# Eight places for turned queries, own memory for the last tiles, weight casts in other blocks, and expert rows added to the output by the DMA

### Which function is being tuned?

```python
x = x + attention(layernorm(x), w_qkv, b_qkv, w_out, b_out)   # x: 4 x 4096 x 1024, 16 heads of 64, causal, rotary
h = layernorm(x)
probs = softmax(h @ router_w)                                  # 8 experts
w, idx = top_k(probs, 2); w = w / sum(w)
x = x + sum over the two chosen experts of w * (silu(h @ gate) * (h @ up)) @ down   # hidden size 2816
```

### What does the change do?

Four things. (a) Turned queries get eight places, in memory that only the last chunk of stage 1 needs. (b) Tiles 14 and 15 get residual and normalised rows of their own (memory of a finished chunk, and of the attention probabilities), their residual rows are loaded during stage 3, and the four last tiles share one run of the rstd steps after the eight projections. (c) Casts: 66 in stage 1, 120 in stage 3, 45 in stage 4, now six each in blocks 1, 2, 3, 6, 7, 10, 11 and three in block 14. (d) The residual rows are stored straight to `out`; each block adds its weighted rows, now float32, to `out` by an indirect DMA with addition, rows of unfilled places going to 128 spare rows behind the output. `y_s`, the gathers, the VectorE additions and the stores after the last block are gone.

```diff
-CAST1 = 70
+LATE = {1: 6, 2: 6, 3: 6, 6: 6, 7: 6, 10: 6, 11: 6, 14: 3}
+CAST1 = 66
-    out_d = nc.dram_tensor("out", [2048, D], F32, kind="ExternalOutput")
+    out_d = nc.dram_tensor("out", [2048 + 128, D], F32, kind="ExternalOutput")
...
-            qst = [EA(nc.sbuf_tensor(f"qst{i}", [128, 512], BF16)) for i in range(2)]
+            qst = [kT_sb[:, i, SQ:SQ + 512] for i in range(8)]
...
-                        if m >= 2:
-                            e.wait_ge(q_out[m % 2], 16 * (m // 2))
-                        e.activation(qst[m % 2][:, :], ropeP[r % 2][:, :], AF.Copy).then_inc(rope_ev, 1)
+                        if c > 0:
+                            e.wait_ge(q_out[ft], 16 * c)
+                        e.activation(qst[ft], ropeP[r % 2][:, :], AF.Copy).then_inc(rope_ev, 1)
...
+            xr = [xq[:, D:2 * D], EC(nc.sbuf_tensor("xr1", [128, D], F32))[:, :]] * 7
+            xr += [ao[1][:, 4 * i:4 * i + 4, :].rearrange("p a q -> p (a q)").bitcast(F32) for i in range(2)]
+            hx = [EC(nc.sbuf_tensor(f"hx{i}", [128, D], BF16))[:, :] for i in range(2)] * 7
+            hx += [p_sb[:, i, :, :].rearrange("p a q -> p (a q)") for i in range(2)]
...
+                    if g in FREE_AT:
+                        e.wait_ge(t_mm, NSTEP * 2 + 14)
+                        load_x(e, 14)
+                        load_x(e, 15)
...
-                e.dma_start(x2_s[t * 128:(t + 1) * 128, :], xr[q % 2]).then_inc(x2_out[q % 2], 16)
+                e.dma_start(out_d[t * 128:(t + 1) * 128, :], xr[q]).then_inc(x2_out[place_of(q)], 16)
...
-                for s in range(4):
+                for s in range(8):
                     last_step(s)
                     if s % 2 == 1:
-                        norm2(12 + s // 2, NSTEP * 3 + s + 1)
-                for s in range(4, NSTEP - 1):
+                        measure(12 + s // 2, NSTEP * 3 + s + 1)
+                scale_of(0, 3, 15)
+                for i in range(4):
+                    norm2(12 + i)
+                for s in range(8, NSTEP - 1):
                     last_step(s)
-                    if s == 9:
-                        norm2(14, NSTEP * 3 + 6)
-                    if s == 12:
-                        norm2(15, NSTEP * 3 + 8)
...
-            y_sb = [ED(nc.sbuf_tensor(f"y_sb{i}", [128, D], BF16)) for i in range(2)]
+            y_sb = [ED(nc.sbuf_tensor(f"y_sb{i}", [128, D], F32)) for i in range(2)]
...
+                def add_rows(b):
+                    e.wait_ge(y_ev, 2 * b + 2)
+                    if b == 0:
+                        e.wait_ge(ido_rdy, 3)
+                    else:
+                        e.wait_ge(y_out[(b - 1) % 2], 16 * ((b - 1) // 2 + 1))
+                    e.indirect_dma_start(out_d[:, :], bass.IndirectOffsetOnAxis(ap=ido[:, b:b + 1], axis=0),
+                                         y_sb[b % 2][:, :], None, compute_op=ALU.add).then_inc(y_out[b % 2], 16)
...
+                        if s == 3 and b >= 2:
+                            add_rows(b - 2)
                         if s == 4 and b + 1 < NB:
                             gather_rows(b + 1)
-                        if s in ((0, 2, 4, 6, 8, 10) if b <= 4 else (2, 5, 8)) and n_cast < NP:
+                        if s % 2 == 0 and s // 2 < LATE.get(b, 0):
                             cast_pieces(e, n_cast, n_cast + 1)
                             n_cast += 1
+                add_rows(NB - 2)
+                add_rows(NB - 1)
...
-                e.wait_ge(x2t_in, 16 * OT)
-                for ti in range(OT):
-                    e.wait_ge(yg_in[ti], 32)
-                    for w in range(2):
-                        e.tensor_add(x2t[ti], x2t[ti], yg[2 * ti + w]).then_inc(o_sum, 1)
-                        e.wait_ge(o_sum, 2 * ti + w + 1)
```

More of the change, by code:

```diff
@@ L215, in build_program @@
             u_mm, u_done, rope_mm, rope_ev = sem("u_mm"), sem("u_done"), sem("rope_mm"), sem("rope_ev")
-            q_out = [sem("q_out0"), sem("q_out1")]
+            q_out = [sem(f"q_out{i}") for i in range(8)]
             NU = [24 if c < 4 else 16 for c in range(NCH)]
@@ L253, in sync1 @@
                 e.wait_ge(qz0, 3)
-                e.wait_ge(q_out[0], 256)
-                e.wait_ge(q_out[1], 256)
+                for i in range(8):
+                    e.wait_ge(q_out[i], 64)
                 for x in range(4):
@@ L336, in take_lnT @@
                     e.wait_ge(tr_done, n + 1)
+                    if n == 4 * (NCH - 1):
+                        for i in range(8):
+                            e.wait_ge(q_out[i], 64)
                     e.activation(kT_sb[:, :, (c + 1) * 512 + t * 128:(c + 1) * 512 + (t + 1) * 128],
@@ L463, in build_program @@
             onesf = v_sb[:, NT * VT:NT * VT + 128]
[L464 to L469, removed]
+            bst2 = EC(nc.sbuf_tensor("bst2", [128, 4, 12], F32))
+            mv2 = EC(nc.sbuf_tensor("mv2", [128, 4, 2], F32))
+            nvv2 = EC(nc.sbuf_tensor("nvv2", [128, 4], F32))
+            nhi2 = EC(nc.sbuf_tensor("nhi2", [128, 4], I32))
+            rstd2 = EC(nc.sbuf_tensor("rstd2", [128, 4], F32))
+            nuu2 = EC(nc.sbuf_tensor("nuu2", [128, 4], F32))
             top_v = EC(nc.sbuf_tensor("top_v", [128, 4, 8], F32))
@@ L492, in build_program @@
             av_ev, rc_done, bc_mm, ao_done = sem("av_ev"), sem("rc_done"), sem("bc_mm"), sem("ao_done")
-            xr_in = [sem("xr_in0"), sem("xr_in1")]
-            x2_out = [sem("x2_out0"), sem("x2_out1")]
-            h_out = [sem("h_out0"), sem("h_out1")]
+            xr_in = [sem(f"xr_in{i}") for i in range(4)]
+            x2_out = [sem(f"x2_out{i}") for i in range(4)]
+            h_out = [sem(f"h_out{i}") for i in range(4)]
             bo_in, bo_rdy = sem("bo_in"), sem("bo_rdy")
@@ L537, in build_program @@
                         STEP_AT[g] = (k, s)
-                        g += 2
+                        g += 6 if k < 2 and s in (6, 11) else 2
                 g = window(g)
@@ L550, in build_program @@
             assert len(LOAD_AT) == NX - 4
+            FREE_AT = [max(g for g, (k, s) in STEP_AT.items() if k == 2 and s in P_AT) + 2]
             def first_col(j, kp):
@@ L558, in turned, with place_of @@
                 return NSTEP * k + ((10, 13, 16, 19)[i] if k == 3 else (6, 11, 16, 19)[i])
+            def place_of(q):
+                return q % 2 if q < 14 else q - 12
             def tile_of(q):
@@ L577, in sync3 @@
                         store_tile(e, NORM2_AT[g - 6])
-                    if g - 18 in NORM2_AT and NORM2_AT[g - 18] + 2 < OT:
-                        load_x(e, NORM2_AT[g - 18] + 2)
+                    if g - 10 in NORM2_AT and NORM2_AT[g - 10] + 2 < 14:
+                        load_x(e, NORM2_AT[g - 10] + 2)
+                    if g in FREE_AT:
+                        e.wait_ge(t_mm, NSTEP * 2 + 14)
+                        load_x(e, 14)
+                        load_x(e, 15)
                     if g - 3 in PLACE_AT:
@@ L808, in residual, with measure @@
                     slot, oc = 4 * k + u // 2, u % 2
-                    x = xr[slot % 2]
+                    x = xr[slot]
                     if oc == 0:
-                        e.wait_ge(xr_in[slot % 2], 16 * (slot // 2 + 1))
+                        e.wait_ge(xr_in[place_of(slot)], 16 * (slot // 2 + 1) if slot < 14 else 16)
                     e.wait_ge(t_mm, n)
                     e.tensor_add(x[:, oc * 512:(oc + 1) * 512], bank, x[:, oc * 512:(oc + 1) * 512]).then_inc(t_free, 1)
-                def norm2(slot, n):
-                    x = xr[slot % 2]
+                def measure(slot, n):
+                    x = xr[slot]
@@ L817, in norm2 @@
                     e.wait_ge(t_free, n)
-                    e.wait_ge(v_own, own[0])
[L819 to L825, removed]
@@ L826, in norm2, with scale_of @@
-                    e.wait_ge(v_own, own[0])
-                    if slot >= 2:
+                    if slot < 13:
+                        e.wait_ge(v_own, own[0])
+                    e.bn_stats(bst2[:, slot % 4, 0:6], x[:, 0:512])
+                    e.bn_stats(bst2[:, slot % 4, 6:12], x[:, 512:1024]).then_inc(bn_done, 1)
+                def scale_of(a, b, slot):
+                    e.wait_ge(bn_done, slot + 1)
+                    if slot > b - a:
+                        e.wait_ge(ln2_rdy, slot - (b - a))
+                    for i in range(a, b + 1):
+                        ins = e.bn_aggr(mv2[:, i, :], bst2[:, i, :])
+                    ins.then_inc(v_own, 1)
+                    own[0] = rstd_steps(e, v_own, own[0] + 1, mv2[:, a:b + 1, 1], nvv2[:, a:b + 1], nhi2[:, a:b + 1],
+                                        rstd2[:, a:b + 1], nuu2[:, a:b + 1])
+                    e.wait_ge(v_own, own[0])
@@ L828, in norm2 @@
+                def norm2(slot):
+                    i = slot % 4
+                    if slot >= 14:
+                        e.wait_ge(av_mm, NG)
+                    elif slot >= 2:
                         e.wait_ge(t_mm, turned(slot - 2))
```

(31 more changed lines are left out.)

45 lines of the change are left out of this document (12 added, 33 removed).

### What did one profiled run look like?

How to read it: one execution, slowest core, us unless ns; L and a number is a source line. 1 busy time by engine, 2 the same in 40 slices (tenths; PEclk the granted TensorE clock), 3 DMA queues, 4 the chain that set the end, 5 groups by cost and what they waited for, 6 DMA issues and landing times.

```text
span 2709.4 us, 40434 instructions; the slowest of 8 cores (2639.2 to 2709.4 us)
## 1 busy us (share of the span) xinstructions
PE 2227.5 (82%) x11303; PEld 1010.9 (37%) x11303; DVE 1287.9 (48%) x2897; ACT 846.6 (31%) x1280; POOL 622.6 (23%) x745
## 2 busy tenths in 40 slices
PE   5777789888889878763298699898999989898990
PEld 2333334333333333221144244344444444444440
DVE  4643466577665666542543143243433434343435
ACT  1211122688779768450011011111111111111110
POOL 0000000000000000000043243333333333333325
PEclk9888899999999999886599799899999999999995
DMA  9999998799999999949189948717071354453038
GB/s 185 145 143 139 146 144 121 98 112 112 140 138 113 135 143 112 164 97 160 50 99 184 222 72 211 163 37 253 17 232 61 116 173 141 149 168 125 17 106 283
DMA packets 138979, 367.56 MB, mean 136 GB/s; under 512 B 62801, under 2 KB 71377, under 8 KB 126994
## 3 DMA queue, kind: packets, MB, share of 16 engines
q0 software_dynamic: 101584, 287.18, 60.5%
q1 hardware_dynamic: 32578, 73.60, 9.5%
q10 hardware_dynamic: 4608, 4.20, 0.5%
HBM read 1012.72 MB, written 156.57 MB: 432 GB/s over the span
## 4 chain that ended last, share of the span: by engine, by line
PE 34%; DMA 13%; issue 1%; DVE 1%; POOL 1%; ACT 0%; POOLq 0%; DVEq 0%; ACTq 0%; SPq 0%
PE guP L1109 22%; PE yP L1128 10%; DMA v_sb<-wtabs,wrow_i 7%; DMA wtabs<-wtab 5%; PE aTP L1118 1%; DMA kT_sb<-wtabs,wrow_i 1%; POOL v_sb L1074 1%; PE hTP L1094 0%; DMA v_sb<-ys,ypos_i 0%; DVE kT_sb L1282 0%; DVE gp_sb L1266 0%; DVE act_sb L1271 0%; ACT th_sb L1159 0%; DVE lo_1h L1224 0%; DMA xb<-hs,idt 0%
## 5 line engine op out<-in xcount | busy, mean ns | idle before, releaser
L753 ACT ACTIVATE p_sb<-sps 128x1024 bf16<-128x1024 f32 (+3 forms) x640 | 541.8, 894 | 201.2 <-PE sps L634 195.0
L1266 DVE SCALAR_TENSOR_TENSOR gp_sb<-th_sb,guP 128x256 bf16<-128x256 bf16 x429 | 180.8, 421 | 730.0 <-ACT th_sb L1159 730.0
L1159 ACT ACTIVATE th_sb<-guP 128x256 bf16<-128x256 f32 x429 | 164.6, 384 | 1084.7 <-PE guP L1109 1084.6
L1109 PE MATMUL guP<-kT_sb,hgT 128*128 128x512 bf16 x1872 | 450.3, 384 | 30.5 <-DMA kT_sb<-wtabs,wrow_i 28.7
L1109 PE MATMUL guP<-v_sb,hgT 128*128 128x512 bf16 x1560 | 378.7, 387 | 56.3 <-DMA v_sb<-wtabs,wrow_i 49.0
L634 PE MATMUL sps<-xq,kT_sb 128*128 128x512 bf16 (+3 forms) x1280 | 346.0, 352 | 39.1 <-ACT p_sb L753 35.0
L140 POOL DMA_DIRECT2D wtabs<-wtab x231 | 122.9, 532 | 1062.8 <-DMA wtabs<-wtab 1052.5
L649 PE MATMUL aops<-p_sb,v_sb 128*128 128x512 bf16 (+3 forms) x1280 | 344.8, 352 | 0.5 <-DVE p_sb L782 0.3
L1061 POOL DMA_INDIRECT kT_sb<-wtabs,wrow_i x228 | 226.3, 993 | 381.5 <-PE yP L1128 356.9
L1109 PEld LDWEIGHTS guP<-kT_sb,hgT 128*128 128x128 bf16 x1872 | 183.7, 99 | 259.4 <-issue 45.6
L1061 POOL DMA_INDIRECT v_sb<-wtabs,wrow_i x190 | 188.7, 993 | 311.2 <-PE yP L1128 294.4
(11 more groups left out here) (169 smaller groups left out, 1785.7 us busy)
## 6 DMA issues: line engine op xcount, KB each, us to landing
wtabs<-wtab POOLq DMA_DIRECT2D x231, 512.0 KB, 9.9
xq<-xk SPq DMA_DIRECT2D x32, 512.0 KB, 13.1
ys<-y_sb SPq DMA_DIRECT2D x39, 256.0 KB
kT_sb<-wtab POOLq DMA_DIRECT2D x6, 1536.0 KB, 18.2
kT_sb<-x2s SPq DMA_DIRECT2D x16, 512.0 KB, 10.2
out<-kT_sb SPq DMA_DIRECT2D x16, 512.0 KB, 6.9
v_sb<-wtab POOLq DMA_DIRECT2D x5, 1536.0 KB, 42.7
xb<-xk SPq DMA_DIRECT2D x8, 512.0 KB, 13.3
```

The lines of the kernel that those rows point to most:

```text
L753: e.activation(p_sb[:, g % 4, :, c0:512], sps[g % 2][:, :].rearrange("p (a q) -> p a q", a=2)[:, :, c0:512], AF.Exp, scale=0.125).then_inc ...
L1109: ins = e.matmul(guP[n % 2][:, :], hgT[b % 2][:, dt, :], w_sl[s][:, dt * 512:(dt + 1) * 512], start=(dt == 0), stop=(dt == DT - 1))
L1159: e.activation(th_sb[:, :], guP[n % 2][:, 0:256], AF.Tanh, scale=0.5).then_inc(th_done, 1)
L1266: e.scalar_tensor_tensor(gp_sb[:, :], th_sb[:, :], 1.0, guP[n % 2][:, 0:256], ALU.add, ALU.mult).then_inc(gp_done, 1)
```

### What were the times without the change?

| what | value |
|---|---|
| measured time, median of 3 (range) | 2703.15 us (2686.51 to 2895.76) |
| the profiled execution: its own time | 2711.24 us |
| its span, slowest core (5) | 2709.4 us; cores 2639.2 to 2709.4 us |
| PE, DVE, ACT busy | 82%, 48%, 31% of the span |
| stage 1 / stage 3 / first gate-up product of stage 4 | until 490 us / until about 1325 us / from 1350.5 us |
| stage 1: last cast issued; GpSimd's idle time after it | 453.3 us; 35.2 us |
| casts in stage 1: median time from issue to landing | 9.8 us, two in flight |
| stage 3: last normalisation of tile 13 / first turn of tile 12 / last scores of the routing copied | 1249.1 / 1295.0 / 1318.8 us |
| one block in steady state | about 30 us, 111 matmuls in 20 us |
| 1640 to 1720 us (third expert comes in) | 111, 91, 48 and 47 matmuls in the four 20 us stretches, DMA share 0.79 to 1.01 |
| 1840 to 1880 us (fourth expert; no casts left) | 95 and 71 matmuls in the two 20 us stretches |
| last block: store of its rows issued / end of the span | 2648.1 / 2709.4 us |
| store of 512 KB to `out` in the last phase: median to landing | 6.9 us |

### What was predicted before the run?

PE (82% busy) was taken to bound the kernel, with stalls in four stretches of one path; 48 + 38 + 35 + 46 - 5 = 162 us gained, so 2541 us, range 2490 to 2600.

### Did it help?

New time over old: 0.9503, so faster.

The kernel after the change takes 2568.26 us (median of 4 runs), the kernel before 2706.69 us; the ratio is 0.9503, 95% interval 0.9428 to 0.9578. The profiled execution's span is 2568.9 us (cores 2502.6 to 2568.9 us), against 2709.4 us. One run of each kernel's four fell in a slower state, with one die or both at a lower granted clock (2732.47 and 2895.76 us); the ratio and all traces shown are of fast runs.

| stretch on core 5 | before, us | after, us | difference |
|---|---|---|---|
| start to first scores (stage 1) | 490.3 | 449.5 | -40.8 |
| first to last scores | 730.9 | 710.2 | -20.7 |
| last scores to last turn of tile 15 | 96.2 | 48.3 | -47.9 |
| last turn to first gate-up product | 33.1 | 49.9 | +16.8 |
| first to last gate-up product (39 blocks) | 1291.6 | 1293.9 | +2.3 |

What follows compares the result with a forecast made beforehand.

Steps and rivals of the forecast that it cites:

- 48 us in stage 1: Stage 1: eight query places remove nearly all of PE's 48.1 us query and 20.0 us layernorm waits; 48 us taken.
- 38 at the end of stage 3: End of stage 3: own places end PE's 46.3 us wait for tiles 14 and 15; 38 us taken.
- 35 at the changes of expert: Stage 4: new cast blocks avoid most expert changes, where about 42 and 26 us are lost; 35 us taken.
- 46 at the end: Kernel's end: 61 us after the last block's store become one 512 KB addition ending 15 us after the block; 46 us.
- 5 for the additions: Stage 4: cost of 39 additions of 512 KB in a queue with room, GpSimd issues and small VectorE steps; 5 us.
- the casts leave room for some 50 us: Stage 1: casts ended 35 us before it and four fewer end about 20 us earlier, leaving room for some 50.
- the prediction's 20 us: Stage 1: with four fewer casts, the casts end about 20 us earlier.
- the queue has room: Stage 4: the queue, about half busy, has room for 39 additions of 512 KB; part of the 5 us cost.

### Why was the prediction right, and where it was off?

The prediction was that PE stands still in four stretches of one path and that the change frees them: 48 us in stage 1, 38 at the end of stage 3, 35 at the changes of expert, 46 at the end, less 5 for the additions, 162 in sum, 2541 us. Measured were 2568.26 us, 138 us less than before. The direction, the mechanism of three terms in the main, and the range (2490 to 2600 us) held. The 30 us that casts and additions together should have brought in stage 4 did not come at all; 21 us in the attention, which were not in the sum, made up for most of that. That the time stayed within the range is in this part luck.

**The main cause of the 138 us** is that waits on stores and loads that only lack of room forced, and a final pass over all rows, are gone from the path. There are three pieces of like size between the two traces of core 5. From the first scores to the first gate-up product of stage 4 it is 51.8 us less (860.2 and 808.4 us); with the whole of stage 3 put back it is 866 us again and the kernel takes 2610.6 us. From the last gate-up product to the end it is 50.2 us less (67.3 and 17.1 us), since the final pass is gone; this piece is read from the traces, and no kernel put the pass back. Stage 1 is 40.8 us shorter; with two query places again the first scores come at 478 to 490 us instead of 445 to 452 us, and the kernel takes 2599.34 us.

**Stage 1, 48 predicted, 41 measured.** The prediction added 48.1 us behind the query copies and 20.0 us behind late layernorm rows, let nearly all of it go, and held that the casts leave room for some 50 us. The wait behind the query copies vanished (49.5 us over the whole stage). The wait for layernorm rows did not (37.2 us before, 41.4 us after). What PE gained instead were shorter products: where it stands still less its granted clock is higher (0.94 from 60 to 260 us on core 5, 0.86 before), and the same products keep it busy 319.6 us instead of 338.7 us; with two query places again it is 336.7 us. So PE's last product came 66 us earlier, more than predicted. The casts then took 25 us of it back. The prediction read their end from the last issue, 35 us before the end of the stage; but the last cast landed at 464.0 us, 26 us before the first scores at 490.3 us. It lands at 445.9 us now, 18 us earlier, much as the prediction's 20 us, and the first scores follow 3.6 us behind it: 26 + 18 - 4 = 40 us, about what stage 1 gained. That 41 is near 48 is luck: more was freed than predicted, and less room was there.

**End of stage 3, 38 predicted, 31 measured.** The wait of 46.3 us for tiles 14 and 15 is gone and the stretch from last scores to last turn shrank by 47.9 us; 16.8 us came back, because the stage ends only when the last tiles' stores have landed (1231.8 us, VectorE's last work ends at 1216.7 us), behind the loads of the first weights. The prediction named this wait and had it too small.

**The attention, nothing predicted, 21 measured.** The diff issues the loads of residual rows eight attention steps earlier. In the kernel before, VectorE waited 17.0 us once and 6.0 us once for such rows in the last third of the attention, and PE 14.9 and 4.2 us behind it. The prediction had not looked at waits between 1060 and 1220 us. With the loads and gaps between steps alone put back, six of eight cores needed 739 to 744 us for the attention instead of 707 to 717, and the kernel took 2586.41 us.

**The changes of expert, 35 predicted for the casts less 5 for the additions: this is the step that failed.** Summed over the blocks, what they take above an undisturbed block's 30.16 us went from 85 to 96 us a core, 11 us the wrong way.

*The casts.* With the casts alone put back into their old blocks it is 107 us a core, so their move is worth 11 us. It may be up to 23 us, since three kernels that differ from the changed one before stage 4 alone lose only 84 to 90 us in it. On core 0 block 4 went from 70 to 52 us, but block 13, which now has casts near it, from 39 to 47 us. The prediction counted the first of these effects and only named the second.

*The additions.* The prediction read that the DMA engines are about half busy in stage 4 and concluded that the queue has room. That is an average: an undisturbed block takes 30.2 us with the additions as without them, while in the up to seven blocks in which the expert changes the engines are full (share 1.00 in the stretches of 20 us) and PE waits for the new weights. With the additions left out the kernel took 2515.49 us, the time above 30.16 us a block fell from 96 to 49 us a core, and on core 0 late changes of expert, without any casts near, went from 40 to 42 us back to 35 to 37. So the additions cost 46 us a core in the blocks where 5 were predicted (35 us against the lowest of those three kernels). Written over the output instead of added, the same rows left 69 us a core, 2533.32 us: some 26 us are the addition and 20 the 512 KB themselves. Part of this was paid before as well, since the kernel before stored each block's rows with half the bytes: with the casts in their old blocks in both, the kernel with additions loses 107 us a core and the kernel before 85, so the exchange cost 22 us. That the cores come to their changes more nearly together does not explain it: without the additions cores 0 to 3 copied their first rows within 3 us of each other, as they did after the change, and the loss was gone.

The Trainium skill, "Collectives: The Full Stack", section "Stop ④ — SDMA + CCE: where bytes move and the add happens", says of a collective's reduce step that the DMA engines make it read-read-write "with the add free in between". The DMA here is an indirect one with addition to float32 rows in memory, and as a whole it is not as cheap as the plain write: with the engines to itself it occupied all 16 for 3.4 us for 512 KB, the plain write for 1.3 us. That is no contradiction, since no run here tells the second read from the adding itself.

**The end, 46 predicted, 50 measured.** The prediction let the addition end 15 us after the block, at twice or three times a plain store's 6.9 us; from ScalarE's last copies to the end it was 12.5 us. These are 2.1 us to the issue, 6.0 us to the landing and 4.3 us from there to the end, so the addition itself was over-estimated. With the plain write it is 9.8 us, and with no DMA at all it is 9.9 us, so the last addition is worth only 2.6 us.

### What carries over to other kernels?

An average share of busy DMA engines says nothing on what one more DMA costs: price it in the stretch where the engines are full and PE waits for them, and multiply by how often that stretch comes. Replacing a final pass and the stores before it by additions spread over the blocks paid here: 50 us at the end for about 22 us in the blocks (an estimate; the additions as such cost 46). The additions' place inside a block, away from the weights' loads, is where the rest would be sought, and that was not tried. When a wait is removed from a stage, read what else had to be finished by its end, casts and stores above all, since that becomes the new end, and take a DMA's end from its landing, not from its issue. A stall costs PE twice where its granted clock falls with it: compare the busy time of the same products too, not only the waits.

### What did the runs show of the hardware?

- An indirect DMA with addition to float32 rows in memory, alone at the end of the kernel, occupied the 16 DMA engines 3.4 us for 512 KB and landed 5.9 to 6.2 us after its issue; the same DMA without the addition 1.3 us and 3.3 us. Spread over the kernel the estimates by the queue's time are 4.4 and 1.4 us. GpSimd's issue took 1.6 and 1.0 us. Among the weights' loads the addition took up to 28 us to land.
- In the changed kernel the first scores of stage 3 came 3.6 to 3.7 us after the landing of the last cast of stage 1, on the six cores where PE was done before.
- 9.9 us passed between the start of ScalarE's last copies and the end of the span in the kernel whose last block leaves no DMA behind, and 9.8 us with the plain write, which landed 4.3 us before the end.
- In stage 1 from 60 to 260 us the granted clock was 0.84 to 0.89 on all cores of the two kernels in which PE waits some 50 us for the query places, and 0.93 to 0.95 on all cores of five kernels without these waits (in a sixth, the changed kernel, 0.94 on six cores, 0.81 and 0.80 on two). On core 5 the same products took 338.7 and 319.6 us.
- Where PE starved at the first change of expert, with casts in the queue, its granted clock was 0.73 and 0.84 in two stretches of 20 us; with the casts moved 0.83 and 1.00; at the late changes it stayed 1.00.
